# Two-layer graph network kernel: who fetches one gathered tile per period

**Trace summary.** One profiled execution on the slowest core, in us unless ns is written; L12 is line 12 of the kernel. 1 busy time (PEld: TensorE's weight loads), 2 busy tenths in 40 slices (PEclk: granted clock), 3 DMA queues, 4 the chain that ended last, 5 costly groups with the idle time before them and its releaser, 6 DMA issues.

```text
span 1864.0 us, 57424 instructions
## 1 busy us (share of the span) xinstructions
PE 1714.7 (92%) x15997; PEld 1489.6 (80%) x15997; DVE 1688.9 (91%) x3049; ACT 172.6 (9%) x364; POOL 1338.7 (72%) x1424
## 2 busy tenths in 40 slices
PE   8899898989898999989983899999999999999997
PEld 6577677767676777767762899999999999999997
DVE  7999899999999998989988889989898989889895
ACT  6100000000000000000005000000000000000000
POOL 4777777777777776777754777777777777777774
PEclk9999999999999999999995899999999999999998
DMA  8444344443434343434432333333333333333333
GB/s 271 119 107 109 96 107 106 106 107 95 111 102 110 102 110 94 113 93 109 110 97 81 76 79 81 83 75 83 83 76 82 83 76 82 78 80 83 75 83 89
DMA packets 109746, 181.82 MB, mean 98 GB/s; under 512 B 30073, under 2 KB 74481, under 8 KB 109249
## 3 DMA queue, kind: packets, MB, share of 16 engines
q0 software_dynamic: 66672, 113.88, 25.7%
q1 hardware_dynamic: 35592, 61.04, 10.3%
q10 hardware_dynamic: 7112, 2.94, 0.7%
HBM read 170.70 MB, written 7.05 MB: 95 GB/s over the span
## 4 chain that ended last, share of the span: by engine, by line
DVE 34%; PE 29%; issue 21%; ACTq 6%; DVEq 5%; DMA 1%; ACT 0%; POOL 0%; POOLq 0%
PE w_ps L1277 10%; DVE arena L1094 9%; DVE arena L1088 6%; DVE match L1052 5%; ACTq L782 5%; PE sums L1249 4%; PE w_ps L1213 3%; PE sums L1287 3%; PE sums L1253 3%; DVEq L1119 3%; DVE mixed L997 3%; PE hid_ps L1199 2%; DVE turned L1113 2%; PE sums L1270 2%; DVE arena L1102 2%
## 5 line engine op out<-in xcount | busy, mean ns | idle before, releaser
L897 POOL DMA_INDIRECT g<-node_table,src x1378 | 1310.2, 951 | 461.5 <-issue 401.1
L1277 PE MATMUL w_ps<-split,match 128*128 128x320 f32 x3325 | 527.6, 317 | 6.9 <-DVE match L1052 5.7
L1277 PEld LDWEIGHTS w_ps<-split,match 128*128 128x128 f32 x3325 | 500.3, 192 | 11.0 <-DVE match L1052 10.4
L1052 DVE TENSOR_TENSOR match<-hid_ps,node_id_sb 128x3200 fp32r<-128x3200 f32 x105 | 361.4, 3457 | 7.3 <-ACT hid_ps L936 7.3
L1094 DVE TENSOR_TENSOR arena<-w_ps,g 128x384 f32<-128x384 f32 (+3 forms) x693 | 297.7, 457 | 3.0 <-PE w_ps L1213 1.8
L1249 PEld LDWEIGHTS sums<-arena,sel 128*32 128x32 f32 x6448 | 203.7, 111 | 113.9 <-issue 59.2
L1213 PE MATMUL w_ps<-fc_sb,arena 64*128 64x224 f32 x1612 | 227.7, 385 | 60.2 <-issue 29.9
L1001 DVE TENSOR_TENSOR sel<-mixed,sh 128x896 f32<-128x896 f32 x232 | 251.7, 1085 | 27.3 <-DVE mixed L997 0.2
L1253 PE MATMUL sums<-g,sel 128*128 128x160 f32 x1612 | 241.8, 301 | 23.1 <-DMA g<-node_table 19.9
L1249 PE MATMUL sums<-arena,sel 128*32 128x160 f32 x6448 | 246.1, 303 | 15.0 <-DVE g L1036 14.9
L1213 PEld LDWEIGHTS w_ps<-fc_sb,arena 64*128 64x128 f32 x1612 | 169.6, 195 | 101.9 <-DVE arena L1088 47.6
(11 more groups left out here) (113 smaller groups left out, 850.6 us busy)
## 6 DMA issues: line engine op xcount, KB each, us to landing
g<-node_table SPq DMA_DIRECT2D x2304, 0.6 KB
g<-node_table ACTq DMA_DIRECT2D x2304, 0.6 KB
arena<-edge_feat_dram SPq DMA_DIRECT2D x60, 512.0 KB
g<-node_table,src POOLq DMA_INDIRECT x1378
named<-src_rows_dram SPq DMA_DIRECT2D x30, 320.0 KB
named<-src_rows_dram SPq DMA_DIRECT2D x30, 128.0 KB
X<-x_dram SPq DMA_DIRECT2D x5, 400.0 KB, 6.4
sh<-edge_sh_dram SPq DMA_DIRECT2D x1, 1624.0 KB, 9.3
```

What stands on the lines that cost most here:

```text
L897: nc.gpsimd.indirect_dma_start(out=g[:, slot(p, u, j), :], out_offset=None, in_=table[layer], in_offset=bass.IndirectOffsetOnAxis(ap=src[: ...
L1052: nc.vector.tensor_tensor(match[MATCH_OF[i]][:], wanted_of[i].unsqueeze(1).to_broadcast(wide), node_id_sb[:].unsqueeze(2).to_broadcast(wid ...
L1277: last = nc.tensor.matmul(banks[:, BANK_OF[i], 0:2 * D], match[MATCH_OF[i]][:, t, :], split[:, t, :], start=(t == 0), stop=(t == NT - 1))
```

**Starting point.**

- Time, median of 3: 1866.5 us (1864.94 to 1869.56)
- Profiled execution: 1865.85 us, span 1864.0 us
- Granted TensorE clock, mean: 0.965
- PE busy: 1714.7 us (92%)
- DVE busy: 1688.9 us (91%)
- POOL busy: 1338.7 us (72%), of which gathers 1310.2 us (1378)
- ACT busy: 172.6 us (9%)
- Row transfers: 2304 by SyncE, 2304 by ScalarE

**Task.**

```python
# layer 0: n = 3125 nodes, E = 103125 edges, sorted by edge_dst
h_s = s @ lin1_ws * a * _inv(S_IN)                    # 64 scalars a node
h_v = jnp.einsum('nci,cd->ndi', v, lin1_wv) * a[:, :, None] * _inv(V_IN)   # 32 vectors of 3
w = jax.nn.silu(edge_scalars @ fc_w1 * _inv(R)) @ fc_w2 * _inv(FC_HID)
es = h_s[edge_src]                                    # the gather
ev = h_v[edge_src]
...                                                   # products of w, es, ev and edge_attr
agg_s = jax.ops.segment_sum(mid_s, edge_dst, num_segments=n) * inv_nn
agg_v = jax.ops.segment_sum(mid_v, edge_dst, num_segments=n) * inv_nn
# layer 1
ss, vv = (s[src], v[src])                             # the gather
...
m_agg = jax.ops.segment_sum(m, dst, num_segments=n)
return x + jax.nn.relu(h)                             # h: m_agg times two output matrices
```

**Change tried.**

`ROW_TILES` says for each layer how many tiles of a period are fetched row by row. It goes from two to one in both layers: `row_part` of ScalarE returns at once, ScalarE loads no list of rows and issues no row transfers, and for the second turn of a period GpSimd's gather no longer leaves out the tile, so it makes one more indirect DMA a period (nine in each layer). The tile also lies at its ordinary place in `g` then. SyncE's tile stays as it is.

```diff
--- before.py
+++ after.py
@@ -87,7 +87,7 @@
 LEAD = ITERS % PERIOD
 PERIODS = ITERS // PERIOD
 assert LEAD == PERIOD - 1
-ROW_TILES = (2, 2)
+ROW_TILES = (1, 1)
 PARTS = (48, 48, 32)
 SHARES = ((12,) * 8 + (12, 12, 8, 0),) * 2
 AT_ONCE = 12
```

**Effect.** Change in run time: +0.29%.

| | Before | After |
|---|---|---|
| Median | 1868.47 us (19 runs) | 1873.24 us (19 runs) |
| Ratio | | 1.0029, 95% interval 1.0019 to 1.0039 |
| Profiled execution, span | 1864.0 us | 1870.9 us |
| Gathers by GpSimd | 1378 | 1396 |
| Row transfers by ScalarE | 2304 | 0 |

What follows compares the result with a forecast made beforehand. The prediction took GpSimd's gathers to bound the kernel in layer 1, with its lead used up at the end. From 1866.5 us, +8.7 us in layer 1 and +0.3 us in layer 0 gave 1875.5 us, range 1870 to 1880.

Steps and rivals of the forecast that it cites:

- GpSimd bounds layer 1: Layer 1, 1056.5 to 1831 us: GpSimd starts 621 gathers, 1.247 us each with a repeating 0.30 us gap, never truly waiting.
- 11.2 us for nine gathers: Layer 1: nine more gathers at 1.247 us each give GpSimd 11.2 us more work.
- the removed waits of about 20 us: Layer 1: TensorE's nine waits for ScalarE's rows, 21 us, turn into waits for gathers because GpSimd can't follow.
- 2.5 us of the 11.2 are hidden at the end: End of layer 1: VectorE prepares its last selection while TensorE waits for gathers, hiding about 2.5 us of added work.
- Layer 0 at +0.3 us: Layer 0: one more gather a period fits into GpSimd's waits of nearly 4 us; 0, at most +1 us.
- ScalarE's late activations: Layer 0: they end before TensorE needs them, so removing ScalarE's row transfers brings nothing back.
- Forecast +9.0 us: Whole kernel: +8.7 us in layer 1 and +0.3 us in layer 0, from 1866.5 to 1875.5 us.
- The counter-case: Layer 1: GpSimd has lead left or gathers faster, TensorE keeps part of 21 us; half gives 1856 us; faster 0.07.

**Why the prediction was right.**

**The main cause.** In layer 1 GpSimd gathers without a pause, one tile every 1.25 us, for about 790 us, and in the kernel before its lead was down to 2.5 us: its last gather could have come that much later without moving the end. The change gives it nine gathers more. The last one starts 9.36 us later, and the kernel ends 6.9 us later in the profiled executions (0.29% in the ratio, 0.19 to 0.39%). With the nine gathers alone added in layer 1, and ScalarE's row transfers kept, the kernel took 1.0041 times the time before (1.0028 to 1.0055): this part of the change is enough. The whole change made in layer 1 alone gave 1.0042 (1.0026 to 1.0057).

**That GpSimd bounds layer 1** (it was argued from a gap of 0.30 us between gathers that never varied, although GpSimd counted only as 76% busy there): right for the kernel after, and for the kernel before only just. Between GpSimd's last wait of over a microsecond and its last gather lay 789.1 us before and 800.3 us after, 11.2 us for nine gathers, as forecast. But in the kernel before TensorE waited for no gather in layer 1. It took 84.9 us a period, with its waits for ScalarE's rows, and GpSimd 85.0 us for its 68 gathers. The two were level, and the end came through TensorE, 2.5 us behind what GpSimd's gathers allowed. The change takes TensorE's need down to 81.7 us (its period with GpSimd relieved) and GpSimd's up to 86.3 us (69 gathers), and the longer one counts.

**That the removed waits of about 20 us come to nothing**: right. TensorE had waited 19.9 us for ScalarE's late rows in nine waits. With that tile fetched by nobody in layer 1, so with as many gathers as before and no rows to wait for, TensorE waited 19.8 us for gathers instead and the kernel won 0.25%. Only when GpSimd was relieved of three more gathers a period did TensorE wait for no transfer, and the kernel took 0.9828 times the time before.

**That 2.5 us of the 11.2 are hidden at the end**: right, 23.1 us from the last gather to the end before and 20.6 us after. The place is the forecast one, TensorE's wait of 2.56 us for VectorE's selection ahead of the last tile. In the kernel after, the selection was done at 1848.49 us and TensorE was still waiting for rows until 1851.61. In the kernel before the last rows were there by about 1843.5 us (an estimate: the end of the gather, 1841.89, and the 1.61 us that TensorE took to go on after such an end in the kernel after), and TensorE took them at 1845.92, 2.4 us later. That it came out so near is partly luck, for the lead isn't a constant: with the change in layer 0 alone, where layer 1 is as before, it was 4.5 us, with the same wait for the selection in it.

**Layer 0 at +0.3 us**: right within what can be measured. The change there alone gave 0.9993 (0.9981 to 1.0006). GpSimd's waits for buffers shrank by 10.2 us. That ScalarE's late activations cost TensorE nothing was right for all but one of 34: it had waited 2.2 us for one in the last turn, and this wait is gone.

**The size.** Forecast +9.0 us, measured about +5.4 us (3.5 to 7.3), so the forecast increase is too large. That the time itself, 1873.2 us, came within 2.3 us of the forecast 1875.5 is in part luck: the sum started from 1866.5 us, the median of three, and over 19 runs the kernel before took 1868.5. The term missed is the start of layer 1, counted as unchanged: GpSimd's last wait of over a microsecond ended at 1049.98 us, 1.87 us earlier. 11.2 - 1.9 - 2.5 is 6.8 us, the 6.9 us of the profiled executions; the other 1.5 us lie within the spread of the runs. Part of the 1.9 us can be read: ScalarE, with no list of rows to load and no table of row transfers ahead of it, cast the names of the first rows at 1030.27 us instead of 1032.02, and VectorE's first match waits for it. Of this 1.75 us, 0.75 us is the pause right ahead of the cast (0.44 us against 1.19). But with the change in layer 1 alone this wait ended at 1052.26 us, no earlier than before, so the shift isn't attributed to the change with certainty; one trace of each kernel doesn't settle it.

**The counter-case was priced too low.** In it TensorE keeps what its waits for ScalarE's rows had cost, put at 21 us, the sum of the waits. With four gathers a period left out and no rows, so that GpSimd no longer held it up, the kernel ran 32 us faster. The sum left out the clock: in the kernel before, behind six of TensorE's nine waits, its granted clock fell, to a mean of 0.84 to 0.88 over the next 11 us, and the same matmuls took 10.6 to 10.9 us instead of 9.34. The Trainium skill, page "TensorE: Matmul & The Clock Gate", section "What's actually happening", has the array at the lower of two levels by default and lets activity release it. The trace agrees: in layer 1 single matmuls took up to 669 ns against a median of 310, and behind the third wait the clock was back at 1.00 from 1329 to 1340 us, while TensorE went on multiplying.

**What to carry to other kernels.**

An engine that issues indirect DMAs is full long before its busy share says so: add the gap behind each instruction to its length (0.95 + 0.30 us here), and look whether the gap ever grows. Where it doesn't, every instruction moved to that engine costs its full pitch as soon as the lead is used up, and waits taken from another engine only change their name. Compare the last instruction of an engine that never pauses with the end before trusting a chain that gives it 0%. And where two engines need the same time for a period (84.9 and 85.0 us here), relieving one of them alone wins next to nothing (0.25% here), and what is added to the other is lost in full once its lead is gone.

The Trainium skill, page "Perfetto Trace Analysis", section "What "DMA-bound" means", names the issuing engine's sequencer as one of the things such a kernel can be bound on, apart from the DMA engines. The traces agree: GpSimd was issuing all the time while the 16 DMA engines were 32% to 33% busy. It looks for a solid track, however, and here the track has a gap of 0.30 us behind each gather.

**What the runs showed of the hardware.**

A gather of 128 rows of 640 bytes took GpSimd 0.95 us and a gap of 0.30 us in every kernel, with ScalarE's row transfers beside it or without: 774.5 us held 621 gathers with them and 620 without. So these transfers took nothing from GpSimd's pace.

ScalarE needed 4.6 to 4.9 us to issue 12 row transfers with addresses from registers, about 0.4 us each, so its 128 rows cost it some 50 us of issue (an estimate from these) to save GpSimd 1.25 us. It was still the better bargain in layer 1, where the kernel is 0.42% slower without it, since ScalarE had the time.

TensorE's clock didn't fall with the length of the wait alone: behind waits of 2.33 and 2.68 us it stayed at 1.00, and behind one of 1.95 us the next stretch ran at 0.87.
